# A decoder layer on one core: the share of the next batch's scan that is laid next to the attentions, from 0.6 to 1.0

### What does this kernel compute?

```python
# 1. scan block (x normed): in_proj, SiLU, decay a_mod, B_in, C_in, then over time
h = a_t[:, :, None] * a_base * h + b_t[:, None, :] * x_t[:, :, None]
y_t = jnp.einsum('bdn,bn->bd', h, c_t)
...
y = (y + D * x_in) * jax.nn.silu(z)
return residual + y @ out_proj_w
# 2. cross attention on 154 context tokens, then causal self attention on 1024 tokens
logits = jnp.einsum('bhqd,bhkd->bhqk', qh, kh) * scale
attn = jnp.einsum('bhqk,bhkd->bhqd', softmax(logits), vh)
...
# 3. every token through all 8 experts, weighted by the router (top 2)
mid = jax.nn.gelu(jnp.einsum('bsd,edf->bsef', h2, e_w1) + e_b1, approximate=False)
eo = jnp.einsum('bsef,efd->bsed', mid, e_w2) + e_b2
moe = jnp.einsum('bse,bsed->bsd', w, eo)
```

### What does the change do?

One constant of the plan.

`SHARE` is the part of the next scan that is laid beside the attentions. It goes from 0.6 to 1.0. In `after`, a step of the attentions then moves that track on by 235/683 of its length instead of 0.6 times that, and a step of the mixture moves it on by nothing instead of by 0.4 x 235/300. No instruction is added or removed; their order in the queues changes, and with it the bank that each item is given.

```diff
-SCAN_LENGTH, ATTENTION_LENGTH, MIXTURE_LENGTH, SHARE = 235.0, 683.0, 300.0, 0.6
+SCAN_LENGTH, ATTENTION_LENGTH, MIXTURE_LENGTH, SHARE = 235.0, 683.0, 300.0, 1.0
```

### What did one profiled run look like?

The page is one execution under the profiler, slowest core; times in us unless marked ns, Lnnn a source line. Parts: engine busy times, 40 slices in busy tenths (PEclk is TensorE's granted clock), DMA queues, the critical chain, the costliest instruction groups (busy, mean ns, idle before and its releaser), DMA issues.

```text
span 3736.5 us, 49860 instructions
## 1 busy us (share of the span) xinstructions
PE 3374.5 (90%) x19713; PEld 2395.3 (64%) x19713; DVE 2110.4 (56%) x4114; ACT 1374.1 (37%) x2365; POOL 738.8 (20%) x601
## 2 busy tenths in 40 slices
PE   4678998999997999899999799889999898889998
PEld 3555555588875555468887455547887654447887
DVE  4565664656554557554765456655566543644554
ACT  1114444433322543443332344453332253453332
POOL 0021110022222120012233121002323212002331
PEclk9789998999997998989999899998999988899999
DMA  2011111011112121101112221101111212101211
GB/s 66 1 35 44 52 43 32 18 57 54 46 55 62 50 59 31 38 26 54 54 48 67 57 57 48 38 19 43 49 54 47 75 46 67 50 25 52 62 57 46
DMA packets 126091, 175.86 MB, mean 47 GB/s; under 512 B 19908, under 2 KB 88662, under 8 KB 125846
## 3 DMA queue, kind: packets, MB, share of 16 engines
q1 hardware_dynamic: 125858, 172.67, 16.1%
HBM read 148.47 MB, written 24.15 MB: 46 GB/s over the span
## 4 chain that ended last, share of the span: by engine, by line
PE 77%; DVE 8%; ACT 4%; issue 3%; SPq 1%; DMA 1%; DVEq 0%; ACTq 0%
PE PS L1281 19%; PE PS L1295 18%; PE PS L941 7%; PE PS L1201 5%; PE PS L1180 4%; PE PS L1229 3%; PE PS L1150 3%; DVE mx L1782 3%; ACT pt L1415 2%; PE PS L1217 2%; PE PS L1061 2%; PE PS L1023 1%; PE PS L1165 1%; PE PS L1047 1%; PE PS L1209 1%
## 5 line engine op out<-in xcount | busy, mean ns | idle before, releaser
L1295 PE MATMUL PS<-mid,w 128*128 128x512 f32 x3072 | 782.1, 391 | 0.0
L1445 ACT ACTIVATE mid_in<-PS,eb 128x512 f32<-128x512 f32 x512 | 353.1, 690 | 986.0 <-PE PS L1281 985.9
L1295 PEld LDWEIGHTS PS<-mid,w 128*128 128x128 f32 x3072 | 580.0, 189 | 122.0
L1415 ACT ACTIVATE pt<-PS 128x512 f32<-128x512 f32 (+4 forms) x1024 | 469.0, 519 | 374.6 <-PE PS L1180 194.9
L1925 DVE CAST mid<-mid_in 128x512 fp32r<-128x512 f32 x512 | 233.6, 456 | 580.1 <-ACT mid_in L1445 579.6
L1782 DVE TENSOR_REDUCE mx<-PS 128x2 f32<-128x308 f32 (+7 forms) x704 | 462.1, 702 | 156.4 <-PE PS L1154 134.1
L1150 PE MATMUL PS<-keys,qs 96*128 96x154 bf16 (+4 forms) x1280 | 289.5, 322 | 112.9 <-issue 59.1
L1927 DVE TENSOR_TENSOR mid<-mid_in,mid 128x512 fp32r<-128x512 f32 x512 | 377.5, 737 | 17.6
L2043 POOL TENSOR_TENSOR w<-w_in,w 128x512 fp32r<-128x512 f32 x128 | 213.8, 1672 | 815.7 <-ACT w L1437 815.7
L1180 PE MATMUL PS<-qs,keys 99*128 99x512 bf16 (+4 forms) x1024 | 299.7, 351 | 38.7 <-ACT pt L1415 17.9
L1150 PEld LDWEIGHTS PS<-keys,qs 96*128 96x128 bf16 x1280 | 109.7, 106 | 253.2 <-issue 110.9
(11 more groups left out here) (243 smaller groups left out, 5044.5 us busy)
## 6 DMA issues: line engine op xcount, KB each, us to landing
w_in<-in_L_ffn_e_w SPq DMA_DIRECT2D x128, 256.0 KB, 2.8
w1a_in<-in_L_ffn_e_w SPq DMA_DIRECT2D x64, 256.0 KB, 2.8
w1b_in<-in_L_ffn_e_w SPq DMA_DIRECT2D x64, 256.0 KB, 2.9
keys<-k_store SPq DMA_DIRECT2D x48, 192.0 KB, 3.3
raw<-w_store SPq DMA_DIRECT2D x32, 256.0 KB, 3.5
oT<-w_store SPq DMA_DIRECT2D x32, 256.0 KB, 3.4
xq_store<-parts SPq DMA_DIRECT2D x16, 384.0 KB, 2.6
qs<-xq_store SPq DMA_DIRECT2D x32, 192.0 KB, 3.5
```

Of the source, the lines that this page charges most:

```text
L1295: m = nc.tensor.matmul(banks(use)[:, k * BANK:(k + 1) * BANK], w2[:, f, a, k * P:(k + 1) * P], mid[:, n % (LAG + 1), bb, :], start=(f == 0 ...
L1415: nc.scalar.activation(pt[0:ksz, index % 4, j % 2, a:QW], banks(use)[0:ksz, a:QW], ACT.Exp, scale=SCALE).then_inc(evicted["act"], 1)
L1445: nc.scalar.activation(mid_in[:, n % (LAG + 1), BANK:], PS[:, 6 + n % 2, :], ACT.Gelu, bias=eb1[:, e, f:f + 1]).then_inc(gelu_made, 1)
```

### How long did it take before?

| | |
|---|---|
| time, median of 3 runs | 3741.19 us (3731.52 to 3747.82) |
| the profiled execution's own time | 3737.82 us |
| its span | 3736.5 us |
| mean granted TensorE clock | 0.932 |
| TensorE matmul busy (PE) | 3374.5 us, 90% |
| VectorE busy (DVE) | 2110.4 us, 56% |
| ScalarE busy (ACT) | 1374.1 us, 37% |
| GpSimd busy (POOL) | 738.8 us, 20% |
| TensorE's share of the chain that ended last | 77% |

### What was predicted before the run?

TensorE was taken to bound both stages, mixture and attentions. Three scans at 53 us more less 46 us given back made 21 us more; half was put down to rounding, so 10 us more, 3751 us, range 3695 to 3800 us.

### Faster or slower?

Slower: a run takes 0.96% more time than it did.

The changed kernel takes 3775.98 us (median of four runs, 3771.47 to 3778.11), the one before 3743.24 us (four runs, 3731.52 to 3747.82): a ratio of 1.0096, 95% interval 1.0082 to 1.0110, so about 33 us slower. The profiled executions have spans of 3736.5 and 3770.2 us, a difference of 33.7 us.

What follows compares the result with a forecast made beforehand.

Steps and rivals of the forecast that it cites:

- The mixture's term: Mixture with scan and entry 425 us, alone 366; of 59 us some 13 stay for the entry, about 46 go.
- The attentions' term: Attentions: 0.6 of a scan lengthens them from 400 to 480 us; at that rate another 0.4 costs 53 us.
- the clock's rise was in that rate already: Attentions: the clock's rise from 0.87 to 0.91 counted as contained in the 80 us per 0.6 of a scan.
- The sum: Three scans with something beside them: 3 x (53 - 46) = 21 us more, half taken as rounding, leaving 10 us more.
- Idle time: TensorE in the attentions: idle time stays, 55 and 58 us, so the scan did not fill gaps there.
- VectorE: Attentions: its load rises from 58% of the stretch to about 62%, making a few more stalls likelier than fewer.
- The way to a faster kernel: Attentions: a third of moved work fills gaps, 0.4 scan costs 36 us, total 3711 us; faster by over 0.5%: 0.29.

### Why the direction was right and the attention term too small

**What was forecast.** 3751 us, from two terms per batch: a mixture without a scan beside it gives back 46 us, the attentions that take the scan over pay 53 us. The time was 3776 us: the direction was right, but the rise was 33 us against the 10 us forecast.

**The main cause.** TensorE's matmuls spend more time at the half clock of 1.2 GHz. The time of the same matmuls, cut into work at full rate, time added by the half clock (an estimate: half of the busy time there), and idle time, differs by -5.9, +33.8 and +5.9 us between the two kernels, of 33.6 us in all. The profiler shows it as a granted clock of 0.89 and 0.90 in attentions 1 and 2 (those of batches 1 and 2 of 0 to 3), where it was 0.91 and 0.92, over stretches that are also longer (538 and 527 us instead of 465 and 461). Over whole executions the mean clock is 0.922 or 0.923 in all four of the changed kernel and 0.928 to 0.934 in 17 of the one before. It was tested: with 512 matmuls of 256 columns added ahead of small matmuls of the softmax (the negated maxima and the row sums), the changed kernel gave back 44 us of half-clock loss and the one before 18 in the traces. The distance between the two fell from 33.7 to 13.1 us in the profiled executions, and from 33 to 19.5 us by the medians, a fall that is not clear of the noise by itself. Of the 13.1 us left in the traces, 8.2 us are half clock still, 9.8 us idle time and -4.9 us the rest. So the clock is the larger part of the cause by the traces, and idle time the smaller.

**The mixture's term held, slightly small.** It said 46 us; the three mixtures gave back 49.9, 52.7 and 53.7 us. TensorE is busy for 98% of a mixture at a clock of 0.98, and work taken away there came back whole: 52.7 us for 51.4 us less of busy time. The term came out small because of round edges: cut exactly, a mixture with scan and entry takes 436.4 us and the last one 372.6, so 64 us more; less 13 us for the next batch's entry, which stays, that leaves 51.

**The attentions' term was too small.** It took the difference between attentions without a scan and attentions with 0.6 of one, 80 us, and went on at that rate for 53 us per 0.4. Measured were 57.8, 73.2 and 66.0 us. The step that failed is the sentence that the clock's rise was in that rate already, that is, that it would go on. Cut as above, the 80 us are 85 us of work, 6 us of idle time and -11 us of half clock, as TensorE's half-clock time was 104 us in the attentions without a scan and 85 us in the one with 0.6. The forecast thus held some -7 us of half clock for the next 0.4. Measured were +14 and +16 us in attentions 1 and 2, where the half-clock time rose to 116 and 106 us. That is 22 to 23 us more per stage, against 6 to 9 us less for the work itself, where 57 were forecast and 51 and 47 came. That the gain at 0.6 could not be had twice is a reading of single traces: in the last batch's attentions, with no scan beside them, the half-clock time ranges from 70 to 104 us over the kernels measured.

**The sum was nearer before it was halved.** The two terms gave 3 x (53 - 46) = 21 us, and half of that was put down to rounding, which nothing shows. Measured, the attentions' term came out 38 us larger over three batches, the mixtures' gave back 18 us more, the last batch 7 us that nobody forecast: 21 + 38 - 18 - 7 = 34. So the errors partly cancel, and it is in part luck that the total came as close as it did.

**Idle time** was said to stay at what it is, with a few stalls more. In attentions 1 it went from 58 to 66 us, in attentions 2 from 58 to 61 us. That was right in kind.

**VectorE** was named as what makes more stalls likelier, at 62% of the stretch. It came to 59.4%, and with 7/8 of three of its scan operations left out at both shares the distance stayed, 39 us (3724.5 and 3763.4 us). Nothing shows it as the cause, though most of the VectorE work that moved was still in place.

**The way to a faster kernel**, a third of the moved work going into gaps and a better clock, did not happen. The gaps did not take work: with none of a scan beside them the attentions show 53 us of idle time, with 0.6 58 us, with all of it 61 and 66 us.

**No law of the amount.** With the share at 0.0 the kernel took 3770 us, at 0.6 3737 to 3743, at 0.8 3819, at 1.0 3776. At 0.0 the mixture is what pays: it grew by 63 us for work that the attentions gave up for 40. At 0.8 TensorE's idle time grew by 47 us. A term by amount, as in the forecast, could have been off by more than it was.

**What the Trainium skill says of the clock.** The Trainium skill, "TensorE: Matmul & The Clock Gate", Part 1, says that a gate sets the array's clock by how busy TensorE has been lately, half rate when idle and full when busy. The two levels agree with this trace, whose records show 1.0 and 0.5 alone. The start of a batch's attentions agrees as well: 30.7 us at 0.50 with matmuls recorded for 12.60 us of them:

```profile
1182.60:1213.30 30.70, 12.60 (x85) 7.91 (x84) 21.54 (x77) 3.18 (x4) 4.29 (x3) 0.50 0.33 90
```

In other places the trace does not agree, and the measurement decides. In the changed kernel the clock fell at 1558.1 us after 5.00 us in which TensorE was recorded as busy throughout, and at 1291.9 us after 6.43 of 6.90 us, to stay at half for 13.70 us in which it was never idle. Before the one fall stood the router's matmuls with 8 columns or one row, before the other, beside wider work, matmuls that fill 3 columns of the array or use 16 to 32 of its rows. Whether that is the reason was not tested.

**What stays open.** Why the order at 0.6 keeps the clock up better than those at 0.8 and 1.0 was not isolated. Most falls follow a stretch with 0.5 us or more of idle time in 5, as all 29 in the attentions 0 to 2 of the kernel before do. The changed kernel has 8 others, with 72 us at half clock. Some stand behind the small matmuls of the softmax or of the router, which were there before too, some behind those of the moved scan. Short waits, small matmuls and the scan's transposes change together with the order, and no run takes them apart.

### What carries over to other kernels?

Before extrapolating what a stage charges for added work, split its time into idle time, time added by the half clock and the rest: a rate that contains a rise of the clock is a bargain that may not repeat. An engine that is 88% busy is no proof of room: here 53 to 66 us of idle time per stage stayed whatever was laid beside them, while a stage at 98% gave back 52.7 us for 51.4 us less of work. And a constant that steers a greedy order is tuned by measuring several values; two neighbours (0.6 and 0.8) lay 2.1% apart with nothing smooth between them.

### What was not expected of the hardware?

- TensorE's clock fell, and stayed low, while it was recorded as busy: at 1558.1 us after 5.00 of 5.00 us, and from 1291.9 us on 13.70 us at 0.50 with 13.70 us of matmuls.
- Added matmuls were partly free: 512 of them, 66 us of work, lengthened the changed kernel by 10 us and the one before by 29 us, by the medians.
